# Token embedding of an audio tower: one fp32 product per patch element where there were three of split parts, and whole-group input loads

## The edit

The input is no longer split: each group and each half of the outputs gets 16 matmuls of type float32 (90 channels, without the six rows of padding) where there were 48 of type float32r (96 rows). The weight slices are turned and copied once by ScalarE, without a low part. The input is loaded a whole group at a time into four buffers, the first load being issued right after that of the weights; a buffer is loaded again when the products of its group are done. The loop over groups is written out in place of a loop on each engine. The matmul's moving operand still takes every sixteenth column of the buffer.

```diff
-            wT_high, wT_low = sb("tok_wT_high", [96, PATCH, C], F32R), sb("tok_wT_low", [96, PATCH, C], F32R)
+            wT = sb("tok_wT", [CH, PATCH, C])
-            xs = [sb(f"x_half{a}", [96, HB, N * PATCH]) for a in range(2)]
-            high = [sb(f"x_high{i}", [96, GB, N * PATCH], F32R) for i in range(2)]
-            low = [sb(f"x_low{i}", [96, GB, N * PATCH], F32R) for i in range(2)]
+            xs = [sb(f"x_group{s}", [CH, GB, N * PATCH]) for s in range(SLOTS)]
...
             @block.sync
             def _(sp):
                 sp.dma_start(w_nat[:, :, :], inp["L0_tok_W"].rearrange("(h e) f -> e h f", h=2)).then_inc(w_in, 16)
...
-                for a in range(2):
-                    sp.wait_ge(padded, a + 1)
-                    sp.dma_start(xs[a][0:CH, :, :], x_d[HB * a:HB * a + HB].rearrange("b c t -> c b t")).then_inc(x_in[a], 16)
-                with sp.Fori(0, G - 1) as g:
-                    for a in range(2):
-                        sp.wait_ge(split_done[a], g + 1)
-                        sp.dma_start(xs[a][0:CH, :, :], x_d[bass.ds((g + 1) * GB + HB * a, HB)].rearrange("b c t -> c b t"))\
-                          .then_inc(x_in[a], 16)
+                for g in range(G):
+                    if g >= SLOTS:
+                        sp.wait_ge(y_done[1], g - SLOTS + 1)
+                    sp.dma_start(xs[g % SLOTS][:, :, :], x_d[GB * g:GB * g + GB].rearrange("b c t -> c b t"))\
+                      .then_inc(x_in[g % SLOTS], 16)
...
             @block.tensor
...
-                with pe.Fori(0, G // 2) as i:
-                    for s in range(2):
-                        pe.wait_ge(low_made[s], i * 2 + 2)
-                        pe.wait_ge(y_kept_act[s], i + 1)
-                        pe.wait_ge(y_kept_dve[s], i + 1)
-                        parts = ((wT_high, low[s]), (wT_low, high[s]), (wT_high, high[s]))
-                        for n, (w, x) in enumerate(parts):
-                            for k in range(2):
-                                cols, rows = seg(k)
-                                for p in range(PATCH):
-                                    mm = pe.matmul(psY[s][k][0:rows, 0:GT], w[:, p, cols], x[:, :, p:N * PATCH:PATCH],
-                                                   start=(n == 0 and p == 0), stop=(n == 2 and p == PATCH - 1))
-                        mm.then_inc(y_done[s], 1)
+                for g in range(G):
+                    pe.wait_ge(x_in[g % SLOTS], 16 * (g // SLOTS) + 16)
+                    for k in range(2):
+                        cols, rows = seg(k)
+                        if g >= 2:
+                            pe.wait_ge((y_kept_act, y_kept_dve)[k], g - 1)
+                        for p in range(PATCH):
+                            mm = pe.matmul(psY[g % 2][k][0:rows, 0:GT], wT[:, p, cols], xs[g % SLOTS][:, :, p:N * PATCH:PATCH],
+                                           start=(p == 0), stop=(p == PATCH - 1))
+                        mm.then_inc(y_done[k], 1)
...
             @block.vector
...
-                        dve.tensor_tensor(low[s][:, half(a), :], xs[a][:, :, :], high[s][:, half(a), :].bitcast(F32),
-                                          ALU.subtract).then_inc(low_made[s], 1)
...
             @block.scalar
...
-                        act.activation(high[s][:, half(a), :], xs[a][:, :, :], ACT.Copy).then_inc(high_made[s], 1)
```

More of the change, by code:

```diff
@@ L16 @@
 F32 = mybir.dt.float32
-F32R = mybir.dt.float32r
 I32 = mybir.dt.int32
@@ L127, in embed @@
         x_d = inp["x"][:, :, 0:N * PATCH]
-        HB = GB // 2
+        SLOTS = 4
         with ExitStack() as ctx:
@@ L141, in embed @@
             w_in, b_in = sem("tok_w_in"), sem("tok_b_in")
[L142 to L151, removed]
+            x_in = [sem(f"x_in{s}") for s in range(SLOTS)]
+            turned, wT_made = sem("tok_turned"), sem("tok_wT_made")
+            const_made = sem("const_made")
+            y_done = [sem(f"y_done{k}") for k in range(2)]
+            y_kept_act, y_kept_dve = sem("y_kept_act"), sem("y_kept_dve")
             block = ctx.enter_context(nc.Block())
-            half = lambda a: slice(HB * a, HB * a + HB)
             @block.sync
@@ L157, in _ @@
                 sp.dma_start(w_nat[:, :, :], inp["L0_tok_W"].rearrange("(h e) f -> e h f", h=2)).then_inc(w_in, 16)
-                sp.dma_start(bias[0:CA, 0:1], inp["L0_tok_b"][0:CA].rearrange("(e a) -> e a", a=1)).then_inc(b_in, 16)
-                sp.dma_start(bias[0:CB, 1:2], inp["L0_tok_b"][CA:C].rearrange("(e a) -> e a", a=1)).then_inc(b_in, 16)
-                for a in range(2):
-                    sp.wait_ge(padded, a + 1)
-                    sp.dma_start(xs[a][0:CH, :, :], x_d[HB * a:HB * a + HB].rearrange("b c t -> c b t")).then_inc(x_in[a], 16)
-                with sp.Fori(0, G - 1) as g:
-                    for a in range(2):
-                        sp.wait_ge(split_done[a], g + 1)
-                        sp.dma_start(xs[a][0:CH, :, :], x_d[bass.ds((g + 1) * GB + HB * a, HB)].rearrange("b c t -> c b t"))\
-                          .then_inc(x_in[a], 16)
+                for g in range(G):
[3 more added lines that the diff above has]
+                      .then_inc(x_in[g % SLOTS], 16)
+                    if g == 0:
+                        sp.dma_start(bias[0:CA, 0:1], inp["L0_tok_b"][0:CA].rearrange("(e a) -> e a", a=1)).then_inc(b_in, 16)
+                        sp.dma_start(bias[0:CB, 1:2], inp["L0_tok_b"][CA:C].rearrange("(e a) -> e a", a=1)).then_inc(b_in, 16)
             @block.gpsimd
@@ L185, in _ @@
                 pe.wait_ge(wT_made, PATCH // 2)
-                for s in range(2):
-                    pe.sem_inc(y_done[s], 1)
-                with pe.Fori(0, G // 2) as i:
-                    for s in range(2):
-                        pe.wait_ge(low_made[s], i * 2 + 2)
-                        pe.wait_ge(y_kept_act[s], i + 1)
-                        pe.wait_ge(y_kept_dve[s], i + 1)
-                        parts = ((wT_high, low[s]), (wT_low, high[s]), (wT_high, high[s]))
-                        for n, (w, x) in enumerate(parts):
-                            for k in range(2):
-                                cols, rows = seg(k)
-                                for p in range(PATCH):
-                                    mm = pe.matmul(psY[s][k][0:rows, 0:GT], w[:, p, cols], x[:, :, p:N * PATCH:PATCH],
-                                                   start=(n == 0 and p == 0), stop=(n == 2 and p == PATCH - 1))
-                        mm.then_inc(y_done[s], 1)
[L202 to L214, removed]
+                for g in range(G):
[8 more added lines that the diff above has]
+                        mm.then_inc(y_done[k], 1)
+            two_weights = lambda k: wT[:, 2 * k:2 * k + 2, :].rearrange("c p e -> c (p e)")
             @block.vector
             def _(dve):
-                for a in range(2):
-                    dve.memset(xs[a][64:96, :, :], 0.0).then_inc(padded, 1)
                 dve.wait_ge(const_made, 5)
@@ L223, in _ @@
                 dve.wait_ge(const_made, CONSTANTS)
[L225 to L232, removed]
@@ L233, in _ @@
-                dve.wait_ge(b_in, 32)
[L234 to L240, removed]
-                        dve.tensor_tensor(low[s][:, half(a), :], xs[a][:, :, :], high[s][:, half(a), :].bitcast(F32),
-                                          ALU.subtract).then_inc(low_made[s], 1)
-                        dve.wait_ge(low_made[s], i * 2 + a + 1)
-                        dve.sem_inc(split_done[a], 1)
@@ L246, in keep @@
[L246 to L251, removed]
+                dve.wait_ge(b_in, 32)
+                for g in range(G):
+                    dve.wait_ge(y_done[1], g + 1)
+                    dve.tensor_scalar(hT[1][0:CB, GT * g:GT * g + GT], psY[g % 2][1][0:CB, 0:GT],
+                                      bias[0:CB, 1:2], None, ALU.add).then_inc(y_kept_dve, 1)
@@ L253, in _ @@
             @block.scalar
             def _(act):
-                act.wait_ge(wT_padded, 2)
                 for k in range(PATCH // 2):
                     act.wait_ge(turned, k + 1)
-                    act.activation(two_weights(wT_high, k), psT[k % 2][0:CH, 0:384], ACT.Copy).then_inc(wT_high_made, 1)
+                    act.activation(two_weights(k), psT[k % 2][0:CH, 0:384], ACT.Copy).then_inc(wT_made, 1)
                 act.wait_ge(b_in, 32)
-                for s in range(2):
-                    act.sem_inc(y_kept_act[s], 1)
@@ L275, in _ @@
-                over_groups(act, split, keep)
+                for g in range(G):
+                    act.wait_ge(y_done[0], g + 1)
+                    act.activation(hT[0][:, GT * g:GT * g + GT], psY[g % 2][0][0:CA, 0:GT], ACT.Identity,
+                                   bias=bias[0:CA, 0:1]).then_inc(y_kept_act, 1)
     def layernorm(self, name, load_next=None):
```

## The program it belongs to

```python
def _L0_tok_ref(x, W, b):            # x (64, 90, 750), W (192, 1440), b (192,)
    PATCH = 16
    B, C, T = x.shape
    n = T // PATCH                   # 46
    patches = x[:, :, :n * PATCH].reshape(B, C, n, PATCH)
    patches = patches.transpose(0, 2, 1, 3).reshape(B, n, C * PATCH)
    return jnp.einsum('bnf,ef->bne', patches, W) + b

h = _L0_tok_ref(x, L0_tok_W, L0_tok_b)
h = h + attention(layernorm(h))      # L0: softmax attention, 12 heads
h = h + experts(layernorm(h))        # L0: 4 experts, top 1
h = h + attention(layernorm(h))      # L1: heads mixed by small networks
h = h + experts(layernorm(h))        # L1: 8 experts, top 2
```

## Where the time went without the edit

| | before |
|---|---|
| time, median of 3 runs | 2160.1 us (2159.77 to 2177.37) |
| span of the profiled execution | 2157.5 us |
| mean granted TensorE clock over the span | 0.870 of full speed |
| PE busy | 1867.8 us (87%), 9483 matmuls |
| VectorE busy | 990.2 us (46%) |
| ScalarE busy | 619.7 us (29%) |
| moved by DMA over the span | 78.15 MB, mean 36 GB/s |

### Its profile

The page is one execution under the profiler, slowest core; times in us unless marked ns, Lnnn a source line. Parts: engine busy times, 40 slices in busy tenths (PEclk is TensorE's granted clock), DMA queues, the critical chain, the costliest instruction groups (busy, mean ns, idle before and its releaser), DMA issues. The chain is left out here.

```text
span 2157.5 us, 28681 instructions
## 1 busy us (share of the span) xinstructions
PE 1867.8 (87%) x9483; PEld 1281.6 (59%) x9484; DVE 990.2 (46%) x2020; ACT 619.7 (29%) x920; POOL 179.1 (8%) x239
## 2 busy tenths in 40 slices
PE   5999978999998469957899999999997809999991
PEld 4888745666655447735555555555555806777771
DVE  4222064555544212224486778677766332222223
ACT  2222032232222012202165556555652201111110
POOL 1000000000000210040000000000000043000045
PEclk9999976878866579966899999999997558999996
DMA  5322000000001411110000000000000772111123
GB/s 139 79 61 57 0 11 1 0 0 0 0 0 38 125 40 31 33 50 9 0 1 1 0 0 0 0 0 0 0 0 0 182 233 69 32 33 33 33 71 88
DMA packets 70370, 78.15 MB, mean 36 GB/s; under 512 B 6836, under 2 KB 59767, under 8 KB 70330
## 3 DMA queue, kind: packets, MB, share of 16 engines
q1 hardware_dynamic: 63420, 64.10, 11.2%
q0 software_dynamic: 6912, 13.58, 2.1%
HBM read 47.87 MB, written 29.79 MB: 36 GB/s over the span
## 5 line engine op out<-in xcount | busy, mean ns | idle before, releaser
L927 PE MATMUL a_ps_ring<-a_kmix,a_q_masked 102*92 102x368 f32 x768 | 253.7, 475 | 14.5 <-ACT a_kmix L1014 8.1
L1676 PE MATMUL ffn_ps_hid<-ffn_w,ffn_xt 96*128 (+1 forms) x632 | 224.6, 498 | 0.6 <-issue 0.6
L1087 DVE SCALAR_TENSOR_TENSOR a_mid<-a_maps,a_conv_wide,a_mid 92x368 f32<-92x368 f32 x336 | 200.9, 598 | 11.9
L1726 ACT ACTIVATE ffn_hid<-ffn_ps_hid 128x768 f32<-128x768 f32 x79 | 64.1, 811 | 453.9 <-PE ffn_ps_hid L1676 453.9
L927 PEld LDWEIGHTS a_ps_ring<-a_kmix,a_q_masked 102*92 102x92 f32 x768 | 116.8, 159 | 118.4 <-issue 33.0
L1044 ACT ACTIVATE a_maps<-a_ps_ring 92x736 f32<-92x736 f32 x192 | 149.7, 780 | 118.0 <-PE a_ps_ring L927 118.0
L1693 PE MATMUL ffn_ps_y<-ffn_w,ffn_hidT 128*128 x948 | 167.2, 326 | 2.5 <-DVE ffn_hidT L1738 2.5
L902 PE MATMUL a_ps_ring<-xT,a_kmixT 96*96 (+3 forms) x512 | 164.9, 473 | 0.0
L1676 PEld LDWEIGHTS ffn_ps_hid<-ffn_w,ffn_xt 96*128 96x128 f32 (+1 forms) x632 | 116.8, 195 | 68.4 <-issue 7.2
L1693 PEld LDWEIGHTS ffn_ps_y<-ffn_w,ffn_hidT 128*128 128x128 f32 x948 | 152.2, 190 | 3.5 <-issue 3.0
L1734 DVE COPY ffn_xt<-ffn_ps_x_turned 96x256 f32<-96x256 f32 x79 | 33.2, 420 | 212.9 <-PE ffn_ps_x_turned L1664 212.9
(11 more groups left out here) (237 smaller groups left out, 2715.8 us busy)
## 6 DMA issues: line engine op xcount, KB each, us to landing
x_half<-in_x SPq DMA_DIRECT2D x16, 1035.0 KB, 7.9
ffn_x_tile<-ffn_sorted_x SPq DMA_DIRECT2D x79, 96.0 KB, 1.9
ffn_sorted_y<-ffn_y SPq DMA_DIRECT2D x79, 96.0 KB, 1.6
ffn_sorted_x<-zeros SPq DMA_DIRECT2D x1, 5088.0 KB, 18.6
ffn_sorted_y<-zeros SPq DMA_DIRECT2D x1, 5088.0 KB, 21.0
ffn_w<-in_L_ffn_W SPq DMA_DIRECT2D x2, 2304.0 KB
ffn_w<-in_L_ffn_W SPq DMA_DIRECT2D x8, 576.0 KB
ffn_sorted_x<-zeros SPq DMA_DIRECT2D x1, 2496.0 KB, 10.3
```

The source lines that it names most:

```text
L927: mm = pe.matmul(ring[job % 2][0:NN, j, 0:O1 * N], qm[:, p // 3, p % 3, b, :], kmix[:, p // 3, b, :, :], start=True, stop=True)
L1087: ins = dve.scalar_tensor_tensor(out=mid[p % 2][:, :, :], in0=m[:, :, o, :], scalar=const(p, W2 + o), in1=mid[p % 2][:, :, :], op0=ALU.mul ...
L1676: mm = pe.matmul(psH[s][:, half, 0:F // 2], xt[s][0:r, k, :], w1[k][0:r, :, :].rearrange("c e f -> c (e f)")[:, bass.ds(e * F + half * (F ...
L1726: act.activation(hid[s][:, :].rearrange("p (a f) -> p a f", a=2), psH[s][:, :, 0:F // 2], func).then_inc(h_kept[s], 1)
```

## On the chip

New time over old: 1.040, so slower.

| | before | after |
|---|---|---|
| time, median | 2159.9 us (4 runs) | 2240.6 us (4 runs) |
| ratio to before | | 1.040 (95% interval 1.034 to 1.046) |
| span of the profiled execution | 2157.5 us | 2235.6 us |
| start of the embedding's products | 28.82 us | 18.39 us |
| end of the embedding's products | 268.77 us | 334.86 us |

What follows compares the result with a forecast made beforehand. TensorE was taken to bound the embedding: products start near 18 us, take 84 us, end near 102 us instead of 268.8, 167 us less, or 1993 us; 1996 us allowing for a short load wait, range 1984 to 2082 us.

Steps and rivals of the forecast that it cites:

- What bounds the stage: Embedding: TensorE's products bound it, before at 244.0 us over 768 matmuls and still after the change, with loads the next limit.
- The earlier start: Embedding: products can start near 18 us instead of 28.82 us, weights and first group needing about 15 us to load.
- 329 ns each, at full clock: Embedding: a plain float32 matmul over 368 columns priced from the second attention's row; 256 of them 84.2 us.
- a plain row of the second attention: Profile row of plain float32 over 368 columns, contiguous operand, read as 105.4 us for 320 matmuls, 329 ns each.
- the 318 ns of the float32r rows: Embedding before the change: three split products, 244.0 us over 768 matmuls, read as 318 ns each.
- The doubtful term: Embedding's stride: if each plain product walks the strided operand twice at 318 ns, 256 take 163 us, kernel 2072 us.
- The strongest way to the other side: Embedding: four strided walks per plain matmul, 1272 ns; products 326 us, kernel 2235 us; chance of slower by over 1% 0.06.
- the 344 us of that sum: Embedding's end if plain float32 takes four strided walks a matmul and the products last 326 us.

## Afterwards

### Why the prediction was wrong

It forecast 1996 us, 164 us less, and the kernel took 2240.6 us, 80.6 us more.

What bounds the stage was right. TensorE's products set the end of the embedding before and after the change, the loads stay hidden behind them (4.5 us of idle time, all ahead of the first), and the first layer norm follows 1.6 us behind the last product in both. The earlier start was right too: first product forecast at 18 us, measured at 18.39 us instead of 28.82 us.

**The step that failed** is "329 ns each, at full clock", times 256, equal to 84.2 us of plain products: the price of one matmul, read from a plain row of the second attention. They took 316.5 us. It was wrong by two factors, one of two and one of nearly two (618 / 329 = 1.88).

The first is the count. A plain float32 matmul stands in the trace as two records: 512 for the 256 that the changed program issues. The 320 records of the second attention that were read as matmuls were 160 of them, about 659 ns each; the program issues 384 there in all, where the trace of the kernel before has 768 records. At the same speed the change's matmuls need 512 x 329 ns = 168 us, and 160.8 us were measured when 96 rows and contiguous columns let them run at full clock. The Trainium skill says, in "FP8 and Floating Point Precision", under TensorE Precision Notes, that a true fp32 product is four passes through the array; the trace of the changed kernel agrees in the sum, with two records of two cycles a column each (1236 ns, against 4 x 307 = 1227 ns at 1.2 GHz).

The second is the clock. The page prints 9 tenths and the stretches print 1.00 for the whole embedding, before and after, and the prediction took that as read. The durations say 1.2 GHz: one float32r matmul of 368 columns took 312 ns (240.0 us / 768; one cycle a column is 307 ns), one plain record 618 ns (two are 613 ns). In both traces the first record of the clock is a rise, at 275.6 us before and 340.3 us after, in the layer norm behind the embedding, and there the same layer norm product goes from 821 to 473 ns under an unchanged print of 1.00. What is printed ahead of the first record is therefore a default, and the mean clock of the pages (0.870 before, 0.866 after) counts the embedding as full. So the 318 ns of the float32r rows, at the lower clock, were set beside the 329 ns of a row at the higher one.

**The main cause of the measured outcome**: in this stage, which ran at the lower clock before and after, one plain float32 matmul costs four walks over its 368 columns (1236 ns, about 309 ns each), and the three float32r matmuls that it replaces cost three (937 ns, 312 ns each). Replacing three products by one adds 76.5 us of TensorE time, the earlier start returns 10.4 us, and the embedding ends 66.1 us later.

The clock did not differ between the two kernels here, so it does not make the changed one the slower; it spoilt the forecast, which set prices taken at two clocks side by side. With 96 rows and contiguous columns, which leaves out the sampling of the patches, the same 512 records took 160.8 us and the kernel 2069.6 us in one run. With 96 rows at the old step of 16 they took 316.5 us, with 90 rows and contiguous columns 314.3 us. At the full clock the plain type is not the cheaper one either: when the split products read neighbouring columns, each took 167 ns, three of them about 500 ns, against 2 x 309 = 618 ns for one plain matmul. The Trainium skill says, in "TensorE: Matmul & The Clock Gate", under What's actually happening, that the throttled state is the default and that activity releases it. The run with 96 rows and contiguous columns agrees, its record falling from 821 to 472 ns; the changed kernel and the runs with only one of the two edits stayed at the default through more than 310 us in which the PE column reads fully busy, so a busy column is no proof that the clock has risen.

The doubtful term was named, the stride, but wrongly mechanised. The prediction let each plain product walk the strided operand twice, at 318 ns a walk; there were four walks, of about 309 ns each. At the lower clock it costs next to nothing: with 90 rows 614 ns a record at step 1, 618 ns at step 16. With 96 rows it does double the record, 314 to 618 ns, and the clock stays low with it. Which of the two sets the pace at step 16 is not shown: no run has a product at that step at the full clock. At a step of 2 float32r took 327 ns a record while the clock was still full, as long as at the lower one, so a higher clock need not make a strided product faster.

The strongest way to the other side was the true one: four walks at 318 ns, 1272 ns a matmul, 326 us, 2235 us. Measured were 1236 ns, 316.5 us and 2240.6 us. It was dismissed by the 329 ns of the plain row, which was half a matmul at twice the clock. That its 2235 us lie so near is in part luck: the 318 ns were taken for a strided walk at full clock and belong to one at the lower clock, the embedding ended 9 us before the 344 us of that sum, and 12 us of the slowdown lie outside the embedding.

The remaining part of the slowdown, some 12 us of the longer span, lies in the unchanged first layer norm, attention and start of the experts. That stretch took 500.6 us before and 513.7 us after, and 480.1 to 528.7 us in the five experiments, which share its code. The lower mean clock fits (0.70 after, 0.73 before, over it), but this was not tested.

### What to carry to other kernels

Divide a row's busy time by the matmuls that the program issues, not by the records, before a plain float32 row is used as the price of another matmul. Where a print of the clock has not yet changed since the start, take the clock from durations: columns over time, or a shape that occurs again later. Compare two products at the same clock and with the same operand form. A stage that runs at the lower clock for its whole length may offer a factor of two that no count of its instructions shows; here it came only with contiguous columns and 96 rows together, so ask which form of the operands keeps the clock there before the products themselves are changed.

### What the runs showed of the hardware that was not expected

The clock stayed at its lower level (1.2 GHz) through some 316 us of back-to-back plain matmuls, with 90 rows at steps 1, 2, 4 and 16 and with 96 rows at step 16. With 96 rows at step 1, in one run, it rose 4.7 us after the first of them. What in the six rows of zeros makes this difference, no run shows.

At full clock the step costs float32r dearly: 167 ns a record at step 1 and 327 ns at step 2, which is about what the lower clock takes, and the clock fell to that level 4.6 us after the change to step 2. The Trainium skill says, in "SBUF — State Buffer", in the note on SBUF "cachelines", that an fp32 stride of up to four elements is free; the 327 ns at a step of two differ, and the measurement decides.
